# Cross-attention values and softmax sums in one TensorE pass, divided by query on VectorE

## The chip, the cores and the metric

The kernel runs on one core of one Trainium2 chip. The metric is the device time of one execution in microseconds (us); the number of a kernel is the median over its runs.

## The reference, cut to what matters

32 sequences of 128 tokens of width 128, with a context of the same shape, go through four blocks, each added to the residual stream: a gated cross-attention with rotary embedding and a distance bias (L0_xattn, 16 heads of 8), two layers of local attention and a gated feed-forward (L0_ffn), a masked cross-attention (L1_xattn, 16 heads of 8), and a mixture of 8 experts with 2 picked (L1_ffn). The change touches the two cross-attentions, at the last lines of this:

```python
scores = jnp.einsum('bhqd,bhkd->bhqk', Q, K) / math.sqrt(DK)
scores = jnp.where(mask == 0, jnp.float32(-1000000000.0), scores)
attn = jax.nn.softmax(scores, axis=-1)
out = jnp.einsum('bhqk,bhkd->bhqd', attn, V)
out = out.transpose(0, 2, 1, 3).reshape(query.shape[0], query.shape[1], D)
return out @ Wo.T + bo
```

The first block is alike, with a bias in place of the mask and a gate on the output.

## The kernel before, in words

The program is a list of stages: the first cross-attention (narrow_stage with first=True, tiles named n1_), twice a wide local attention (w_) and a feed-forward (m_), the second cross-attention (narrow_stage with first=False, tiles n2_; the profile writes n_ for both), and the experts (x_). Every engine runs through the same list of slots (slots_in_order, L1830). A cross-attention handles one sequence per slot in a software pipeline: at slot i its slot functions (vector L374, gpsimd L508, scalar L623, tensor L853) do each step for the sequence i minus a fixed lag. The order of the steps in a slot is written out by hand for each engine, and engines meet only at semaphores. The two cross-attentions have different orders. The first stage's slots run to 41 and its wide successor begins at slot 34; the second stage's last slots run beside the experts' first.

One sequence q goes this way. ScalarE normalizes it; TensorE turns it (turn_inputs, L693) into x_bank, a PSUM bank of 512 columns that many steps share; ScalarE takes it out; TensorE projects queries, keys (project, L712) and values (project_v, L723). The first scores (scores, L732) fill s_bank and q_low, each with 8 heads by 128 keys; VectorE takes their row maxima (row_max, L318, two reductions), and splits them into two bf16 parts (shifts, L325: lines 332 and 335). TensorE turns those (turn_shift, L775), ScalarE takes them out (take_shiftT, L581), and lowered_scores (L783) makes the scores a second time, with keys on the partitions, bias or mask first (L794 or L805), then the product (L810), then minus the maximum (L816). In the first stage turn_shift of the next sequence stands inside lowered_scores, right after the bias matmuls of L794 (L797). In the second stage turn_shift stands after values.

ScalarE's exponential (L588) turns the lowered scores into prob, 4 groups k of 4 heads v, [key, k, v, query]. TensorE then makes two things from prob for each sequence: values (L820) multiplies each of the 16 heads with the 32 columns of vm in which only that head's 8 values are not zero, and four heads v add up in the same 32 rows of y_bank; sums (L834) does the same with a constant table ones_of in place of vm, so that columns 128 to 255 of y_bank hold the softmax sum of each head, repeated over its 8 rows. Both are 16 fp32 matmuls of 128x32 weights with 128 moving columns, which the profile counts as 32 each. The last matmul of sums signals pv_ready. VectorE's divide (L338) takes the reciprocal of the 128x128 sums (L341) and multiplies (L344) into attT, and outputs (L842) multiplies attT with the output weights into y_bank's columns 256 and up. ScalarE's gate (take_gate, L598, first stage only) and VectorE's take_output (L347) follow.

The order around the change, on TensorE: in the first stage scores(i-2), turn_inputs(i), values(i-4), project_v(i-1), sums(i-4), lowered_scores(i-3), outputs(i-4), project(i); in the second scores(i-2), project(i-1), project_v(i-1), outputs(i-5), lowered_scores(i-3), values(i-4), turn_output(i-12), turn_shift(i-2), sums(i-4), turn_inputs(i). turn_output (L760) serves the experts' router and also writes x_bank; ScalarE empties it with L608 and L610. turn_inputs(i) of the second stage waits for shiftT_ready of i-2 (L586) and, from i = 12 on, for zT_ready (L608) and logits_ready (L610) of the same slot. On VectorE in the first stage: row_max twice, shifts (i-2), divide(i-4), add_gated and z_moments (i-5), moments(i+5), take_output(i-4), rotate(i). In the second: row_max, take_output(i-5), row_max, shifts(i-2), moments, z_moments, divide(i-4), and behind it what the experts' router has in that slot.

take_v (L570) copies the values of a sequence into vm, one of VM buffers (3 in the first stage, 4 in the second), and waits for pv_ready of q - VM. The rest of vm is zeroed once per stage by GpSimd (zeros, L419).

Of the kernel before, what the change touches and what calls it, by code (L numbers as in the profile page):

```python
# [50 lines left out]
_at = 0  # L51
for _name, _n in (("ident", P), ("rope_c", 2 * P), ("rope_s", 2 * P), ("ones_of", 4 * 32),
                  ("hmask", 4), ("xpos_c", 2 * WD), ("xpos_s", 2 * WD), ("iota", EXPERTS)):
    CF[_name] = slice(_at, _at + _n)
    _at += _n
# [48 lines left out]
def within(p, count):  # L104

    return not isinstance(p, int) or 0 <= p < count
# [8 lines left out]
def run_steps(eng, step, count, ahead, behind):  # L115
# [6 lines left out]
    for it in range(count - ahead, count + behind):  # L122
# [6 lines left out]
               "high_ready", "shift_ready", "shiftT_psum", "shiftT_ready", "shifted_ready", "exp_done",  # L129
               "pv_ready", "inv_ready", "att_ready", "ao_ready", "gate_ready", "ao_taken", "mix_step", "x_done",  # L130
               "z_stats_ready", "z_mv_ready", "z_moment_step", "z_moments_ready"]


def narrow_stage(nc, g, s, first):


# [12 lines left out]
    with ExitStack() as ctx:  # L149
# [18 lines left out]
        pick = cb[:, CB["pick"]].rearrange("p (v k) -> p v k", v=4)  # L168
        ones_of = cf[:, CF["ones_of"]].rearrange("p (v c) -> p v c", v=4)
        bias = cb[:, CB["bias"]].rearrange("p (r t k) -> p r t k", r=4, t=3)  # L170
# [24 lines left out]
        else:  # L195
            prob.insert(0, sb("prob0", [P, 4, 4, P]))
        inv_sum = [sb(f"inv_sum{u}", [P, P]) for u in range(2)]
        attT = [sb(f"attT{u}", [P, P]) for u in range(2)]
# [55 lines left out]
        def vector(dve):  # L254
# [70 lines left out]
            def shifts(q):  # L325
                u = q % 2
                by_group = lambda ap: ap.rearrange("p (a c) -> p a c", a=4)
                if q == 0:
                    dve.wait_ge(s["setup_zeros"], 5 if first else 5 + 6)
                wait(dve, "max_ready", q, 2, 2)  # L330
                wait(dve, "shiftT_psum", q - 2)
                dve.tensor_copy(by_group(shift[u][:, :])[:, :, 0:4],
                                by_group(negmax[u][:, :])).then_inc(s["high_ready"], 1)
                wait(dve, "high_ready", q)
                dve.tensor_tensor(by_group(shift[u][:, :])[:, :, 4:8], by_group(negmax[u][:, :]),
                                  by_group(shift[u][:, :])[:, :, 0:4], ALU.subtract).then_inc(s["shift_ready"], 1)

            def divide(q):  # L338
                u = q % 2
                wait(dve, "pv_ready", q)  # L340
                dve.reciprocal(inv_sum[u][:, :], y_bank[:, P:2 * P]).then_inc(s["inv_ready"], 1)  # L341
                wait(dve, "inv_ready", q)
                wait(dve, "ao_ready", q - 2)
                dve.tensor_tensor(attT[u][:, :], y_bank[:, 0:P], inv_sum[u][:, :], ALU.mult).then_inc(  # L344
                    s["att_ready"], 1)

# [65 lines left out]
        def gpsimd(pool):  # L412
# [6 lines left out]
            def zeros():  # L419
                if not first:  # L420

                    pool.wait_ge(g["wide"]["z_done"], LAYERS * NSEQ)
                for u in range(2):
                    pool.memset(shift[u][:, :], 0.0).then_inc(s["setup_zeros"], 1)
                for u in range(VM):
                    pool.memset(vm[u][:, :, :], 0.0).then_inc(s["setup_zeros"], 1)

            minus_half = g["minus_half"]
# [102 lines left out]
        def scalar(act):  # L531
# [38 lines left out]
            def take_v(q):  # L570
                if q == 0:
                    act.wait_ge(s["setup_zeros"], 5 if first else 5 + 6)
                wait(act, "v_psum", q)
# [92 lines left out]
        def tensor(pe):  # L666
# [153 lines left out]
            def values(q):  # L820
# [6 lines left out]
                wait(pe, "exp_done", q, 4, 4)  # L827
                wait(pe, "ao_taken" if first else "x_done", q - 1)
                for v in range(4):
                    for k in range(4):  # L830
                        pe.matmul(y_bank[32 * k:32 * k + 32, 0:P], vm[q % VM][:, k, 32 * v:32 * v + 32], prob[u][:, k, v, :],  # L831
                                  start=(v == 0), stop=(v == 3), skip_group_check=True)

            def sums(q):  # L834
                u = q % 2
                for v in range(4):
                    for k in range(4):
                        last = pe.matmul(y_bank[32 * k:32 * k + 32, P:2 * P], ones_of[:, v, :], prob[u][:, k, v, :],  # L838
                                         start=(v == 0), stop=(v == 3), skip_group_check=True)
                last.then_inc(s["pv_ready"], 1)  # L840
# [12 lines left out]
            def slot(i):  # L853
                if i == 0 and not first:
                    set_up()
                if first:
# [6 lines left out]
                    if within(i - 1, NSEQ):  # L863
                        project_v(i - 1)
                    if within(i - 4, NSEQ):
                        sums(i - 4)
                    if within(i - 3, NSEQ):
# [9 lines left out]
                else:  # L877
# [13 lines left out]
                    if within(i - 2, NSEQ):  # L891
                        turn_shift(i - 2)
                    if within(i - 4, NSEQ):
                        sums(i - 4)
                    if within(i, NSEQ):
# [1111 lines left out]
def constants():  # L2007
# [16 lines left out]
    cf[:, CF["hmask"]] = dim[:, None] // ND % 4 == variant  # L2024
    cf[:, CF["ones_of"]] = np.repeat(np.eye(4), ND, 1).reshape(1, 4 * 32)

# [57 lines left out]
```

## Time and profile before

| | |
|---|---|
| median of 3 runs | 1457.91 us (1453.72 to 1458.64) |
| the profiled execution | 1464.13 us |
| its span, first to last instruction | 1462.3 us |
| mean granted TensorE clock | 0.98 of full |
| busy: TensorE matmul / VectorE / ScalarE / GpSimd | 93% / 72% / 65% / 47% of the span |
| matmuls of values (L831) and sums (L838) | 2048 records each, 69.7 and 70.9 us busy |

In the timeline a row gives start (us from the span's start), length in us, engine, line, operation, output<-inputs, shapes and a count; merged instructions of one line share a row. PE is the matmul, PEld the weight load. In brackets stands the idle time of the engine before the row and what ended it.

### The profile page before, as it was taken

The numbers are of one execution on the slowest core, as the hardware profiler recorded it, in microseconds if no ns is written. First come the engines' busy times: TensorE is split into PE (matmuls) and PEld (weight loads), VectorE is DVE, ScalarE is ACT, GpSimd is POOL, SyncE is SP. The second block draws the span as 40 slices with busy tenths as digits, with TensorE's granted clock in tenths as the row PEclk, the third lists the DMA queues.
The fourth block names the chain that finished last, engine by engine and source line by source line (L and its number), as shares of the span: only waits on it lengthen the run. The fifth ranks groups of instructions, "written<-read, shape, count | busy, mean of one in ns | idle before, by whom it ended". The sixth has DMA issues, their size and how long they took to land. (4 is left out here: it accounts for less than half of the span.)

```text
span 1462.3 us, 42159 instructions
## 1 busy us (share of the span) xinstructions
PE 1364.2 (93%) x16630; PEld 962.0 (66%) x16630; DVE 1059.5 (72%) x2489; ACT 944.1 (65%) x2499; POOL 687.0 (47%) x841
## 2 busy tenths in 40 slices
PE   4999999879999998897999999979989999989999
PEld 3677777547776776564677777755556666657776
DVE  4788888578888887574888888857646667656665
ACT  2455555479888887334888888843456776755533
POOL 4454544289888886114788888822112111100000
PEclk9999999999999999899999999989989999999999
DMA  8200000000000000000000000002200000000000
GB/s 230 70 3 4 4 3 3 3 1 4 6 5 5 5 5 5 4 1 1 1 5 5 5 5 5 5 7 60 59 2 2 3 3 3 2 3 8 16 15 22
DMA packets 36436, 21.88 MB, mean 15 GB/s; under 512 B 13149, under 2 KB 35218, under 8 KB 35986
## 3 DMA queue, kind: packets, MB, share of 16 engines
q1 hardware_dynamic: 36242, 19.19, 5.1%
q8 instruction: 134, 2.20, 0.6%
q14 instruction: 60, 0.49, 0.1%
HBM read 12.91 MB, written 2.10 MB: 10 GB/s over the span
## 5 line engine op out<-in xcount | busy, mean ns | idle before, releaser
L1179 ACT ACTIVATE w_prob_l<-w_score_bank_l,w_bias_l,w_inv_norm_l 128x128 f32<-128x128 f32 x512 | 226.1, 471 | 5.6 <-DVE w_bias_l L1041 5.5
L1108 POOL TENSOR_TENSOR w_half_turn_l<-w_raw_l,w_rot_s_l 128x256 f32<-128x256 f32 x256 | 203.9, 826 | 45.1 <-ACT w_raw_l L1151 45.1
L1125 POOL TENSOR_TENSOR w_inv_norm_l<-w_clipped_l,minus_half 128x16 f32<-128x16 f32 x64 | 204.3, 3192 | 5.7 <-ACT w_prob_l L1179 0.6
L1037 DVE TENSOR_REDUCE w_negmax_l<-w_score_bank_l 128x8 f32<-128x1024 f32 x64 | 78.4, 1225 | 81.8 <-PE w_score_bank_l L1274 81.8
L1231 PE MATMUL w_qk_bank_l<-w_qkv,w_hT_l 128*128 128x512 f32 x256 | 124.3, 609 | 10.5 <-DVE w_rot_l L1016 6.9
L322 DVE TENSOR_REDUCE n_negmax<-n_q_low 128x8 f32<-128x1024 f32 x64 | 78.3, 1224 | 47.5 <-PE n_q_low L756 47.3
L1179 ACT ACTIVATION_READ_ACCUMULATOR w_prob_l<-w_score_bank_l,w_bias_l,w_inv_norm_l 128x1 f32 x512 | 112.5, 220 | 0.0
L341 DVE RECIPROCAL n_inv_sum<-n_y_bank 128x128 f32<-128x128 f32 x64 | 61.3, 958 | 69.4 <-PE n_y_bank L838 68.2
L595 ACT ACTIVATE n_prob<-n_q_low 128x512 f32<-128x512 f32 x128 | 72.7, 595 | 50.4 <-PE n_q_bank L816 50.4
L1702 DVE SCALAR_TENSOR_TENSOR x_all<-x_y,x_weight,x_all 128x128 f32<-128x128 f32 x256 | 72.1, 344 | 44.7 <-PE x_y L1812 44.4
L439 POOL TENSOR_SCALAR n_var_eps<-n_mv 128x8 f32<-128x8 f32 (+1 forms) x16 | 3.2, 200 | 206.5 <-DVE n_mv L306 176.7
L1114 POOL TENSOR_TENSOR w_prob_l<-w_prob_l,w_inv_sum_l 128x512 f32<-128x512 f32 x64 | 67.0, 1046 | 69.3 <-DVE w_inv_sum_l L1048 69.3
L1749 ACT ACTIVATE x_hg<-x_hid,e_b 128x512 f32<-128x512 f32 x72 | 49.1, 687 | 70.4 <-PE x_hid L1785 70.4
L1812 PEld LDWEIGHTS x_y<-e_w,x_hg 128*128 128x128 f32 x576 | 76.1, 192 | 26.7 <-issue 25.6
L1307 PEld LDWEIGHTS w_out_bank_l<-w_o,w_attT_l 128*128 128x128 f32 x512 | 69.0, 198 | 31.4 <-issue 27.8
L1016 DVE TENSOR_TENSOR w_rot_l<-w_qk_bank_l,w_rot_c_l 128x512 f32<-128x512 f32 x128 | 81.7, 677 | 6.4 <-ACT w_square_l L1155 6.4
L1151 ACT ACTIVATE w_raw_l<-w_qk_bank_l 128x1024 f32<-128x1024 f32 x64 | 65.6, 1025 | 25.4 <-PE w_qk_bank_l L1231 25.3
L756 PEld LDWEIGHTS n_s_bank<-n_qk,n_qm 32*128 32x128 f32 x1024 | 66.3, 194 | 23.4 <-issue 20.1
L756 PE MATMUL n_s_bank<-n_qk,n_qm 32*128 32x128 f32 x1024 | 78.0, 292 | 3.8 <-DVE n_fixed L262 2.2
L1489 ACT ACTIVATE m_gel_l<-m_gate_l,m_b 128x512 f32<-128x512 f32 (+1 forms) x48 | 32.9, 685 | 75.2 <-PE m_gate_l L1536 74.0
L1297 PE MATMUL w_v_bank_l<-w_probT_l,w_value_l 128*64 128x128 f32 x1024 | 71.8, 284 | 9.7 <-DVE w_probT_l L1065 3.1
L565 ACT ACTIVATE n_qm<-n_x_bank,n_q_bias,n_q_gain 128x128 f32<-128x128 f32 x128 | 48.1, 457 | 50.6 <-PE n_x_bank L729 50.6
(230 smaller groups left out, 4082.2 us busy)
## 6 DMA issues: line engine op xcount, KB each, us to landing
mask<-in_mask SPq DMA_DIRECT2D x4, 512.0 KB, 7.0
out<-x_all SPq DMA_DIRECT2D x8, 256.0 KB, 2.3
before<-z_all SPq DMA_DIRECT2D x16, 127.0 KB
x_all<-in_x SPq DMA_DIRECT2D x3, 512.0 KB, 7.1
ctx_all<-in_ctx SPq DMA_DIRECT2D x3, 512.0 KB, 7.0
w_qkv<-in_L_ffn_wqkv SPq DMA_DIRECT2D x2, 768.0 KB
e_w<-in_L_ffn_w SPq DMA_DIRECT2D x2, 512.0 KB
mask<-neg_mask SPq DMA_DIRECT2D x2, 512.0 KB, 5.4
```

The lines of the kernel that those rows point to most:

```text
L322: dve.tensor_reduce(negmax[q % 2][:, at:at + 8], bank[:, :].rearrange("p (h k) -> p h k", h=8), AX.X, ALU.max, negate=True).then_inc(s["ma ...
L595: act.activation(prob[u][:, k, :, :].rearrange("p v t -> p (v t)"), q_bank[k], ACT.Exp).then_inc(s["exp_done"], 1)
L756: last = pe.matmul(first_scores[b][:, P * v:P * v + P], qm[u][rows32, v, :], qk[u][rows32, 1, :], start=first, stop=True, skip_group_check ...
L1016: last = dve.tensor_tensor(by_head(rot[u]), by_head(qk_bank), rot_c[:, a, :].unsqueeze(1).broadcast_to([P, WH, WD]), ALU.mult)
L1037: dve.tensor_reduce(negmax[u][:, :], score_bank[:, :].rearrange("p (h k) -> p h k", h=WH), AX.X, ALU.max, negate=True).then_inc(s["max_rea ...
L1108: last = pool.tensor_tensor(half(half_turn, t), half(raw, 1 - t), table, ALU.mult)
L1125: pool.tensor_tensor(inv_norm[u][:, :], clipped[u][:, :], g["minus_half"][:, 0:2 * WH], ALU.pow).then_inc(s["inv_norm_ready"], 1)
L1179: last = act.activation(prob[u][:, slot, :], score_bank[:, slot * P:(slot + 1) * P], ACT.Exp, scale=inv_norm[u][:, head:head + 1], bias=bi ...
L1231: last = pe.matmul(qk_bank[:, IN * a:IN * (a + 1)], hT[q % 3][:, :], wqkv[:, IN * a:IN * (a + 1)], start=True, stop=True)
L1297: last = pe.matmul(v_bank[row:row + WD, col:col + P], value[q % 3][:, h, :], probT[q % 2][:, 4 * (h % 2) + h // 2, :], start=True, stop=True)
L1702: last = dve.scalar_tensor_tensor(out=x, in0=y[k % 3][:, j, :], scalar=weight[:, GROUP * t + j, e:e + 1], in1=x, op0=ALU.mult, op1=ALU.add)
L1812: last = pe.matmul(y[k % 3][:, j, :], hg[k % 3][:, j * P:(j + 1) * P], w2[:, e, :], start=(e < E), stop=True)
```

## The change

values now gives its two products in one pass. Between the 8 value columns of a head and the zeros of vm stands a column of ones (written once per stage by GpSimd), and the 32-column window of a head is moved so that only two heads v share 32 rows: head v mod 2 has rows 16 (v mod 2) to +7 for its values and row +8 for its sum. The heads v = 0, 1 go to y_bank's columns 0 to 127, v = 2, 3 to 128 to 255. sums is gone, pv_ready is signalled by the last matmul of values, and the constant table ones_of (128 columns) is no longer loaded. divide has four dependent steps on VectorE in place of two, each behind a semaphore of its own: turn the 32x32 blocks of y_bank's 256 columns into SBUF (now queries are on the partitions), reciprocal of 16 sums, multiply 128x128, turn the 32x32 blocks back into attT.

```diff
             def divide(q):
-                u = q % 2
+
+                sums = by_query[:, :].rearrange("p (x c) -> p x c", c=16)[:, :, ND]
+                halves = by_query[:, :].rearrange("p (r b h c) -> p r b h c", r=2, b=4, h=2)[:, :, :, :, 0:ND]
+                inverse = inv_sum[:, :].rearrange("p (r b h) -> p r b h", r=2, b=4).unsqueeze(4).broadcast_to(
+                    [P, 2, 4, 2, ND])
                 wait(dve, "pv_ready", q)
-                dve.reciprocal(inv_sum[u][:, :], y_bank[:, P:2 * P]).then_inc(s["inv_ready"], 1)
+                dve.transpose(by_query[:, :], y_bank[:, 0:2 * P]).then_inc(s["by_query_ready"], 1)
+                wait(dve, "by_query_ready", q)
+                dve.reciprocal(inv_sum[:, :], sums).then_inc(s["inv_ready"], 1)
                 wait(dve, "inv_ready", q)
+                dve.tensor_tensor(att[:, :].rearrange("p (b r h c) -> p r b h c", r=2, b=4, h=2), halves, inverse,
+                                  ALU.mult).then_inc(s["divided"], 1)
+                wait(dve, "divided", q)
                 wait(dve, "ao_ready", q - 2)
-                dve.tensor_tensor(attT[u][:, :], y_bank[:, 0:P], inv_sum[u][:, :], ALU.mult).then_inc(
-                    s["att_ready"], 1)
+                dve.transpose(attT[q % 2][:, :], att[:, :]).then_inc(s["att_ready"], 1)
...
                 for u in range(VM):
                     pool.memset(vm[u][:, :, :], 0.0).then_inc(s["setup_zeros"], 1)
+                pool.wait_ge(s["setup_zeros"], 5 if first else 8 + 6)
+                for u in range(VM):
+
+                    pool.memset(vm[u][:, :, :].rearrange("p a (v c) -> p a v c", v=4)[:, :, :, ND:ND + 1],
+                                1.0).then_inc(s["setup_zeros"], 1)
...
                 for v in range(4):
+                    at = 40 * v - 16 * (v % 2)
                     for k in range(4):
-                        pe.matmul(y_bank[32 * k:32 * k + 32, 0:P], vm[q % VM][:, k, 32 * v:32 * v + 32], prob[u][:, k, v, :],
-                                  start=(v == 0), stop=(v == 3), skip_group_check=True)
-
-            def sums(q):
-                u = q % 2
-                for v in range(4):
-                    for k in range(4):
-                        last = pe.matmul(y_bank[32 * k:32 * k + 32, P:2 * P], ones_of[:, v, :], prob[u][:, k, v, :],
-                                         start=(v == 0), stop=(v == 3), skip_group_check=True)
+                        last = pe.matmul(y_bank[32 * k:32 * k + 32, P * (v // 2):P * (v // 2) + P],
+                                         vm[q % VM][:, k, at:at + 32], prob[u][:, k, v, :],
+                                         start=(v % 2 == 0), stop=(v % 2 == 1), skip_group_check=True)
                 last.then_inc(s["pv_ready"], 1)
```

Both calls of sums in the tensor slots are taken out; the counts of setup_zeros that divide's and take_v's neighbours wait for grow with the memsets of the ones.

## Rows read from the trace of the kernel before

**Rows 1.** Busy time in stretches of the two cross-attentions (length, PE, PEld, DVE, ACT, POOL, PEclk, DMA, GB/s)
```profile
140.00:240.00 100.00, 99.77 (x2351) 72.76 (x2351) 85.47 (x210) 56.42 (x139) 51.30 (x94) 1.00 0.01 4
1200.00:1310.00 110.00, 105.07 (x2107) 71.98 (x2110) 73.42 (x213) 74.44 (x216) 11.28 (x28) 1.00 0.01 3
```
**Rows 2.** Timeline of one slot of the first stage, TensorE, VectorE
```profile
182.53 0.23 PE L781 MATMUL n_s_bank<-consts_bf,n_shift 128*128 128x128 bf16 x1
...
186.50 0.28 PE L756 MATMUL n_q_low<-n_qk,n_qm 32*128 32x128 f32 x2
...
186.84 1.23 DVE L322 TENSOR_REDUCE n_negmax<-n_q_low 128x8 f32<-128x1024 f32 x1 [0.45 <-PE n_q_low L756]
...
187.08 1.08 PE L831 MATMUL n_y_bank<-n_prob,n_vm 128*32 128x128 f32 x32
...
188.51 1.08 PE L838 MATMUL n_y_bank<-n_prob,consts_f 128*32 128x128 f32 x32
...
189.44 0.18 DVE L335 TENSOR_TENSOR n_shift<-n_negmax,n_shift 128x16 bf16<-128x16 f32 x1
...
189.52 0.41 PE L794 MATMUL n_q_low<-consts_bf 32*32 32x512 bf16 x8
...
189.66 0.96 DVE L341 RECIPROCAL n_inv_sum<-n_y_bank 128x128 f32<-128x128 f32 x1
...
190.37 0.23 PE L781 MATMUL n_s_bank<-consts_bf,n_shift 128*128 128x128 bf16 x1
...
190.65 0.29 DVE L344 TENSOR_TENSOR n_attT<-n_y_bank,n_inv_sum 128x128 f32<-128x128 f32 x1
...
191.83 0.28 PE L845 MATMUL n_y_bank<-n_rows,consts_bf 96*128 96x256 bf16 x1
```
**Rows 3.** Timeline of the wide stage: a ScalarE copy and the weight load behind it
```profile
499.90 1.06 ACT L1169 ACTIVATE w_qkT_l<-w_turn_bank_l 128x1024 f32<-128x1024 f32 x1
...
501.01 0.21 PEld L1267 LDWEIGHTS w_score_bank_l<-consts_bf 128*128 128x128 bf16 x2 [0.29 <-ACT w_qkT_l L1169]
```
**Rows 4.** Groups by shape: line, engine, operation, count | busy us, mean ns | idle before
```profile
L838 PE MATMUL n_y_bank<-n_prob,consts_f 128*32 128x128 f32 x2048 | 70.9, 280 | 0.0
...
L341 DVE RECIPROCAL n_inv_sum<-n_y_bank 128x128 f32<-128x128 f32 x64 | 61.3, 958 | 69.4 <-PE n_y_bank L838 68.2
...
L344 DVE TENSOR_TENSOR n_attT<-n_y_bank,n_inv_sum 128x128 f32<-128x128 f32 x64 | 18.7, 291 | 2.2
...
L314 DVE TENSOR_TENSOR n_turned<-n_x_bank,consts_f 128x256 f32<-128x256 f32 x32 | 13.6, 425 | 19.7 <-PE n_x_bank L720 19.6
...
L1053 DVE RECIPROCAL w_inv_sum_l<-w_row_sum_l 128x4 f32<-128x4 f32 x64 | 10.5, 163 | 7.2 <-ACT w_prob_l L1179 7.2
```
**Rows 5.** Timeline of the second stage, a slot before the router joins
```profile
1113.74 0.28 ACT L586 ACTIVATE n_shiftT<-n_x_bank 128x128 bf16<-128x128 bf16 x1
...
1114.64 0.33 PE L708 MATMUL n_x_bank<-consts_f,n_z_in 128*128 128x128 f32 x1
```
**Rows 6.** Timeline of the second stage, a slot with the router's copies
```profile
1150.24 0.22 PE L781 MATMUL n_x_bank<-consts_bf,n_shift 128*128 128x128 bf16 x1
...
1150.82 0.18 ACT L610 ACTIVATE x_logits<-n_x_bank 128x8 f32<-128x8 f32 x1
...
1151.40 0.33 PE L708 MATMUL n_x_bank<-consts_f,n_z_in 128*128 128x128 f32 x1
```
**Rows 7.** Timeline of the second stage, behind a slot with the router's work on VectorE
```profile
1232.24 0.40 PE L805 MATMUL n_q_low<-neg_maskT,consts_bf 64*64 64x512 bf16 x2 [1.21 <-DVE n_negmax L322]
```
**Rows 8.** Timeline of the second stage's last slots
```profile
1307.31 0.23 PE L845 MATMUL n_y_bank<-n_rows,consts_bf 96*128 96x128 bf16 x1 [1.41 <-DVE n_attT L344]
...
1315.96 1.94 PE L838 MATMUL n_y_bank<-n_prob,consts_f 128*32 128x128 f32 x32
```
**Rows 9.** Timeline of GpSimd at the start
```profile
3.05 1.77 POOL L426 MEMSET n_vm<- 128x640 f32 x3
7.19 0.20 POOL L439 TENSOR_SCALAR n_var_eps<-n_mv 128x8 f32<-128x8 f32 x1 [2.37 <-DVE n_mv L301]
```

More of the change, by code:

```diff
@@ L51 @@
 _at = 0
-for _name, _n in (("ident", P), ("rope_c", 2 * P), ("rope_s", 2 * P), ("ones_of", 4 * 32),
+for _name, _n in (("ident", P), ("rope_c", 2 * P), ("rope_s", 2 * P),
                   ("hmask", 4), ("xpos_c", 2 * WD), ("xpos_s", 2 * WD), ("iota", EXPERTS)):
@@ L129 @@
                "high_ready", "shift_ready", "shiftT_psum", "shiftT_ready", "shifted_ready", "exp_done",
-               "pv_ready", "inv_ready", "att_ready", "ao_ready", "gate_ready", "ao_taken", "mix_step", "x_done",
+               "pv_ready", "by_query_ready", "inv_ready", "divided", "att_ready", "ao_ready", "gate_ready", "ao_taken", "mix_step", "x_done",
                "z_stats_ready", "z_mv_ready", "z_moment_step", "z_moments_ready"]
@@ L168, in narrow_stage @@
         pick = cb[:, CB["pick"]].rearrange("p (v k) -> p v k", v=4)
-        ones_of = cf[:, CF["ones_of"]].rearrange("p (v c) -> p v c", v=4)
         bias = cb[:, CB["bias"]].rearrange("p (r t k) -> p r t k", r=4, t=3)
@@ L196, in narrow_stage @@
             prob.insert(0, sb("prob0", [P, 4, 4, P]))
-        inv_sum = [sb(f"inv_sum{u}", [P, P]) for u in range(2)]
+        by_query, inv_sum, att = sb("by_query", [P, 2 * P]), sb("inv_sum", [P, 16]), sb("att", [P, P])
         attT = [sb(f"attT{u}", [P, P]) for u in range(2)]
@@ L328, in shifts @@
                 if q == 0:
-                    dve.wait_ge(s["setup_zeros"], 5 if first else 5 + 6)
+                    dve.wait_ge(s["setup_zeros"], 8 if first else 8 + 10)
                 wait(dve, "max_ready", q, 2, 2)
@@ L571, in take_v @@
                 if q == 0:
-                    act.wait_ge(s["setup_zeros"], 5 if first else 5 + 6)
+                    act.wait_ge(s["setup_zeros"], 8 if first else 8 + 10)
                 wait(act, "v_psum", q)
@@ L864, in slot @@
                         project_v(i - 1)
-                    if within(i - 4, NSEQ):
-                        sums(i - 4)
                     if within(i - 3, NSEQ):
@@ L892, in slot @@
                         turn_shift(i - 2)
-                    if within(i - 4, NSEQ):
-                        sums(i - 4)
                     if within(i, NSEQ):
@@ L2024, in constants @@
     cf[:, CF["hmask"]] = dim[:, None] // ND % 4 == variant
-    cf[:, CF["ones_of"]] = np.repeat(np.eye(4), ND, 1).reshape(1, 4 * 32)
     idx = np.arange(0, WD, 2, dtype=f)
```

## The prediction

> **What bounds the kernel now.** I read the page first: TensorE's matmuls are busy 93% of the span, so work taken off TensorE can pay. Then the busy time by stretch for the two cross-attentions, since only they change: in the middle of the first, TensorE is busy 99.8 of 100 us at the full granted clock (2.4 GHz), VectorE 85.5; in the second 105.1 of 110 and 73.4 [rows 1]. So TensorE bounds both, but in the first VectorE is close behind. Then the timeline of single slots, because what a removed matmul is worth is decided by what TensorE waits for next. In the first stage turn_shift comes every 190.37 - 182.53 = 7.84 us [rows 2], and the bracketed waits on TensorE's rows are absent: it is never late for anybody.
>
> **What goes.** The 32 records of sums start at 188.51 and the next TensorE work, L794, at 189.52 [rows 2]: 1.01 us per sequence. For 2 stages of 32 sequences that is 64 x 1.01 = 65 us, the saving if nothing else were late. (The 70.9 us busy of L838 [rows 4] count the pipeline's tail, which lies under the next matmuls.) values keeps its 32 records of the same shape; nothing there gets longer. Now what is late next, stage by stage.
>
> **First stage, slots 4 to 33.** Everything after sums would move up by 1.01: L794 to 188.51, turn_shift from 190.37 to 189.36. But turn_shift waits for the second bf16 part of the maxima, L335, which ends at 189.44 + 0.18 = 189.62 [rows 2]. That end hangs on the scores: the last L756 ends at 186.78, the first reduction starts at 186.84, and the four VectorE steps to L335 follow with no gap; divide stands behind them, so none of this moves. From the end of an instruction to the weight load that waited for it are 0.05 us (a ScalarE copy ends at 500.96, the load starts at 501.01) [rows 3]; I take the same for VectorE. So turn_shift starts at 189.67 and gains 0.70, not 1.01: TensorE stands for 0.31 us. Today it has a margin of 0.70, and sums is what fills it.
>
> Next, outputs (L845) waits for att_ready. It stands 191.83 - 190.37 = 1.46 behind turn_shift [rows 2], so at 191.13. divide starts at 189.66 as today, since it queues behind L335, though pv_ready now comes with the end of values. Today it takes 190.94 - 189.66 = 1.28. The new chain, call it D: the turn of 256 PSUM columns as the elementwise row of that shape from PSUM, 0.43 (L314); the reciprocal of 16 columns between 0.163 for 4 and 0.958 for 128, linear: 0.163 + 12 x 6.4 ns = 0.24; the multiply 0.29 as L344; the turn back of 128 columns as the elementwise row of that width, 0.29 [rows 4]. Between dependent VectorE steps lie 0.03 us (189.66 + 0.96 to 190.65) [rows 2]: three gaps, 0.10. D = 0.43 + 0.24 + 0.29 + 0.29 + 0.10 = 1.35. attT is ready at 191.01, the load can start at 191.06: in time by 0.07. No row shows a VectorE turn. Its bounds: a turn can't be had for nothing, so D is at least 0.24 + 0.29 + 0.10 = 0.63, at which nothing changes, since L335 binds anyway; at the most it costs per column what the reciprocal costs, 958 ns for 128, so 1.9 and 0.96, and D = 3.5. I take the elementwise price because a turn reads and writes each element once, like L314. Of D, only what is above 1.42 is paid, in each of the 30 slots: (D - 1.42) x 30.
>
> VectorE as a whole: 85.5 us busy in 100 / 7.84 = 12.8 slots are 6.70 per slot [rows 1], plus 0.07 for the longer divide, against a new slot of 7.14. It holds, narrowly; ScalarE and GpSimd have room, and ScalarE's take_v, which with three buffers waits for pv_ready, is released earlier. Term: 30 x 0.70 = **21.0 us**. Slots 34 and 35 have no turn_shift; there the path is values, sums, divide, outputs: 1.01 - 0.07 each, partly beside the wide stage's start. I count 1 us for both.
>
> A rule speaks against the new divide. Row first: independent VectorE steps follow each other without the 0.03 us, dependent ones do not, and each step carries a fixed part (128 columns take 291 ns, 256 take 425 [rows 4], so some 0.16 us lie outside the columns). The Trainium skill (VectorE: DVE Perf Modes, Rules for kernel authors) says the same more strictly: the pipe drains after each operation, so keep the number of operations small; going from two to four is what it warns of. By rows and rule alike that costs D its growth, and by the sum above this growth fits before outputs.
>
> The same page (The three transpose paths) gives a VectorE turn of 128x128 bf16 as 311 ns, in blocks of 32x32 only; no run here shows one. As an estimate from it, with 133 ns for 128 more columns, D would be 1.39, and the sum the same.
>
> **Second stage.** Here sums stands between turn_shift and turn_inputs, and turn_inputs waits for ScalarE to empty x_bank. In slots 4 to 11: L586 ends at 1114.02, plus 0.05 is 1114.07, against 1114.64 now [rows 5]: 0.57 gained, 8 x 0.57 = 4.6. In slots 12 to 31 the router's copies L608 and L610 must end too: 1150.82 + 0.18 + 0.05 = 1151.05 against 1151.40 [rows 6]: 0.35 gained, 20 x 0.35 = 7.0. So the other 0.66 of sums becomes a wait for ScalarE. This wait hangs on turn_shift itself (1150.24), so it recurs however fast the rest is. Slots 32 to 35 have no turn_inputs. Slot 32 gains 1.0. In 33 and 34 outputs waits for attT by 1.41 [rows 8]; sums leaves that path, divide grows by 0.07, and so 0.95 each. The last sums runs at the lower clock, 1.94 us long [rows 8], about 1.9 gained. Together 4.8. Last, twice in the stage the router's VectorE work behind divide makes the row maxima late: 1.21 of idle TensorE before L805 [rows 7], with smaller ones in the slot ahead. divide now follows values and is done over a us earlier relative to TensorE, so I count 1.2 x 2 = 2.4. Sum: 4.6 + 7.0 + 4.8 + 2.4 = **18.8 us**. divide itself has room here; its next reader is outputs of the following slot.
>
> **Edits with one answer.** The ones cost GpSimd three, then four, small memsets. As full ones they would be 1.77 for three, and 2.37 of idle follow them at the start [rows 9]: nothing, and nothing in the second stage, where they come long before the first value. 64 KB less constants: up to 0.3 us, counted at 0.
>
> Total 21.0 + 1 + 18.8 = 40.8, say 41 us. Against the profiled execution's own 1464.13 that is 1423; that execution is 6.2 above the median of the runs, 1457.91, so the prediction is 1417.
>
> **The rivals.**
> 1. *The turns are dearer* (D from 1.5 to 2.5). For it: no row shows one, fp32 may go at half pace. Twice the column time for both turns adds 0.40 us (384 columns of 1.04 ns): D = 1.75, 0.33 x 30 = 10 us, time 1427; with D = 2.2, 1440. Chance 0.2.
> 2. *The whole 65 us* come out: 1393. Only if L335 and ScalarE's copies are not waited for where the code says they are. Against it: the waits stand in the code and the times in the rows. Chance 0.05.
> 3. *The second stage gives nothing*, the freed time turning into waits for ScalarE: 22 us, 1436. Against it: ScalarE idles a third of that stage [rows 1]. Chance 0.08.
> 4. *Slower*: the divide chain takes over the first stage. Its place is before L845; break-even where (D - 1.42) x 30 = 41, D = 2.8. At the reciprocal's pace (D = 3.5) the stall is 2.1 x 30 = 62 and the time 1479. Against it: a turn does no arithmetic. Chance 0.04.
> 5. *It doesn't do what it says*: moving the windows makes values longer by what sums had, or a D near 2.8 cancels. Time 1458. Chance 0.02.
>
> **How the numbers follow.** The forecast has the rest, 0.61, with its own range 1409 to 1425 (the 0.05 of latency in 58 slots, the tails, the router). The range reaches over most of rivals 1 and 3 and stops short of 2 and 4: 1404 to 1436. A measurement of this kernel can tell about 0.3% (4.4 us) from no change. Faster: the forecast and rivals 1 to 3, 0.94; within 0.3%: 0.02; slower 0.04.
>
> **What would show it.** L838 gone, L831 with 2048 records of the same length. In the first stage turn_shift every 7.1 us with a wait of about 0.3 for L335, none before L845, and VectorE over 90% busy. In the second a wait of 0.2 to 0.9 before L708 for L610 or L586. Two VectorE turns near 0.43 and 0.29. The prediction is wrong if L845 waits for attT in every slot, if turn_shift does not wait, or if a slot of the first stage takes under 7.0 or over 7.3 us.

## The result and the profile after

The changed kernel takes 1424.95 us (median of 4 runs, 1423.23 to 1427.82) against 1458.28 us (4 runs, 1453.72 to 1460.66): ratio 0.9768, 95% interval 0.9746 to 0.9789. A later measurement gave 1424.74 against 1458.87, ratio 0.9770 (0.9750 to 0.9791). The prediction was 1417, range 1404 to 1436, faster with 0.94. Sign and mechanism held; the time is 8 us longer than predicted. Its profiled execution took 1423.23 (span 1421.4), and that is 40.9 below the profiled execution of before, as the sum of 40.8 had it. The medians, however, lie only 33.3 to 34.1 apart. Both have to be explained, and the agreement of 40.9 with 40.8 will turn out to be luck.

The page of the kernel after, its busy times. TensorE has 67 us less busy time and 2048 matmuls fewer than before (1364.2 and 16630); VectorE's busy time has hardly moved (1059.5), in a shorter span:

```profile
span 1421.4 us, 38198 instructions
...
PE 1297.0 (91%) x14582; PEld 904.0 (64%) x14582; DVE 1060.6 (75%) x2617; ACT 943.5 (66%) x2499; POOL 689.1 (48%) x848
```

The busy time by stretch in the same two stretches as [rows 1] (length, PE, PEld, DVE, ACT, POOL, granted clock, DMA share, GB/s):

```profile
140.00:240.00 100.00, 94.63 (x2088) 66.70 (x2080) 90.34 (x247) 61.44 (x152) 56.09 (x101) 1.00 0.01 3
1200.00:1310.00 110.00, 100.56 (x1430) 68.54 (x1430) 74.41 (x257) 75.10 (x198) 7.98 (x20) 1.00 0.02 4
```

In [rows 1] TensorE had 99.8 of 100 us in the first stage; now it idles 5.4 of 100, and VectorE works 90.3. The granted clock is full in both, so none of this is a change of clock.

The groups of the kernel after (busy us, mean ns of one, idle before). These four VectorE rows are the new divide, where [rows 4] had two; the last is TensorE's reader of the result:

```profile
L346 DVE STREAM_TRANSPOSE n_by_query<-n_y_bank 128x256 f32<-128x256 f32 x64 | 28.5, 446 | 19.9 <-PE n_y_bank L847 19.9
...
L350 DVE TENSOR_TENSOR n_att<-n_by_query,n_inv_sum 128x128 f32<-128x128 f32 x64 | 22.1, 346 | 2.2
...
L354 DVE STREAM_TRANSPOSE n_attT<-n_att 128x128 f32<-128x128 f32 x64 | 19.9, 311 | 2.2
...
L348 DVE RECIPROCAL n_inv_sum<-n_by_query 128x16 f32<-128x16 f32 x64 | 16.2, 254 | 2.2
...
L855 PE MATMUL n_y_bank<-n_rows,consts_bf 96*128 96x256 bf16 (+1 forms) x64 | 16.1, 252 | 5.6 <-DVE n_attT L354 5.6
```

The turns cost 446 and 311 ns where 0.43 and 0.29 were estimated, the reciprocal of 16 columns 254 where 0.24. One mean stands out: the multiply has 346 ns, though the row it was priced by, L344 in [rows 4], has 291.

The timeline of the first stage says why. L336 is the old L335, L795 the old turn_shift (L781), L855 the old outputs (L845). First a plain slot, then the next one, in which GpSimd is late:

```profile
178.72 0.18 DVE L336 TENSOR_TENSOR n_shift<-n_negmax,n_shift 128x16 bf16<-128x16 f32 x1
178.81 0.44 DVE L346 STREAM_TRANSPOSE n_by_query<-n_y_bank 128x256 f32<-128x256 f32 x1
178.96 0.23 PE L795 MATMUL n_s_bank<-consts_bf,n_shift 128*128 128x128 bf16 x1 [0.28 <-DVE n_shift L336]
...
179.58 0.29 DVE L350 TENSOR_TENSOR n_att<-n_by_query,n_inv_sum 128x128 f32<-128x128 f32 x1
179.91 0.31 DVE L354 STREAM_TRANSPOSE n_attT<-n_att 128x128 f32<-128x128 f32 x1
...
180.41 0.10 PEld L855 LDWEIGHTS n_y_bank<-n_rows,consts_bf 96*128 96x128 bf16 x1
...
186.09 0.23 PE L795 MATMUL n_s_bank<-consts_bf,n_shift 128*128 128x128 bf16 x1 [0.24 <-DVE n_shift L336]
...
186.70 0.72 POOL L511 TENSOR_TENSOR n_qk<-n_turned 128x256 f32<-128x256 f32 x1
186.72 0.85 DVE L350 TENSOR_TENSOR n_att<-n_by_query,n_inv_sum 128x128 f32<-128x128 f32 x1
187.50 1.04 POOL L519 TENSOR_TENSOR n_qm<-n_qk,consts_f 128x512 f32<-128x512 f32 x1
187.60 0.31 DVE L354 STREAM_TRANSPOSE n_attT<-n_att 128x128 f32<-128x128 f32 x1
187.84 0.85 DVE L371 SCALAR_TENSOR_TENSOR n_mix<-n_gate,n_mix 128x128 f32<-128x128 f32 x1
187.97 0.28 PE L855 MATMUL n_y_bank<-n_rows,consts_bf 96*128 96x256 bf16 x1 [0.36 <-DVE n_attT L354]
```

turn_shift to turn_shift is 186.09 - 178.96 = 7.13, against 7.84 in [rows 2]: the predicted 0.70, with the predicted wait for L336. The divide chain runs from 178.81 to 179.91 + 0.31 = 180.22, D = 1.41, and TensorE loads for L855 at 180.41 without a wait. In the next slot L350 takes 0.85 in place of 0.29, attT ends at 187.91 and L855 waits; so does all that hangs on VectorE, and that slot is 8.08 long (186.09 to 194.17). Its end is late for one more reason: the next L336 too, which also has two inputs in SBUF, takes 0.43 in place of 0.18, beside GpSimd's L505:

```profile
193.62 0.46 POOL L505 TENSOR_TENSOR n_doubled<-n_xn,x_all 128x128 f32<-128x128 f32 x1
...
193.69 0.43 DVE L336 TENSOR_TENSOR n_shift<-n_negmax,n_shift 128x16 bf16<-128x16 f32 x1
```

It happens six times, in every fourth slot: four slots of 8.05 to 8.09, one pair of 7.84 and 7.38, one of 7.65, together 5.2 us beyond 7.14. There GpSimd forms the row statistics of a group of four (L457 and L472, 1.65 and 1.01 us) ahead of its two steps of the slot, an addition (L511) and a product with a mask (L519). The kernel before had the same order on GpSimd, and 7.84 in nearly every slot. The pair of 7.84 and 7.38 is a case of its own: the 7.84 comes from a pause of TensorE inside L808, for which no releaser is found, and the collision behind it then adds only 0.24:

```profile
127.44 0.39 PE L808 MATMUL n_q_bank<-consts_bf 32*32 32x512 bf16 x2 [0.64 <-issue]
```

Such a pause stands in the same slot of e1 (0.64 us), e5 (0.49) and most other runs below; its cause stays open. e4, whose first stage is the same code, has no such pause, and its six collisions alone come to 5.2 us beyond 7.14.

Second stage, timeline of a slot with the router's copies, which answers to [rows 6], and the wait of all such slots from the view of waits (us, times, longest):

```profile
1130.66 0.18 ACT L624 ACTIVATE x_logits<-n_x_bank 128x8 f32<-128x8 f32 x1
...
1131.00 0.14 PEld L722 LDWEIGHTS n_x_bank<-consts_f,n_z_in 128*128 128x128 f32 x1 [0.85 <-issue]
...
1131.03 0.30 PE L722 MATMUL n_x_bank<-consts_f,n_z_in 128*128 128x128 f32 x1 [0.73 <-ACT x_logits L624]
```
```profile
PE n_x_bank L722 <- ACT x_logits L624: 14.0, 19, 0.8
```

TensorE stands 0.73 us in each of these slots before turn_inputs (L722, the old L708), as foreseen. Slots are 6.75 long where they were 7.26, and 7.32 where they were 7.56. From the end of the copy (1130.84) to the load lie 0.16, not the 0.05 of [rows 3].

The balance by stage, from the starts of three TensorE instructions: the first matmul of the wide stage at 266.7 (before: 287.1), the second stage's first turn_shift at 1044.7 (1067.9), the experts at 1280.1 (1321.1). So the first stage gave 20.4 us, the second 41.0 - 23.2 = 17.8, and 2.8 came between the two, in code that is the same.

### The profile page after: what moved, and what is told of

It reads as the page before. It is cut to its first block and busy times, and to the rows that moved or that the text cites. A ratio compares the mean times of both kernels' runs of the same rounds, so it can differ in the third digit from the quotient of the medians.

```text
span 1421.4 us, 38198 instructions
## 1 busy us (share of the span) xinstructions
PE 1297.0 (91%) x14582; PEld 904.0 (64%) x14582; DVE 1060.6 (75%) x2617; ACT 943.5 (66%) x2499; POOL 689.1 (48%) x848
## 5 line engine op out<-in xcount | busy, mean ns | idle before, releaser
L1755 ACT ACTIVATE x_hg<-x_hid,e_b 128x512 f32<-128x512 f32 x72 | 48.9, 687 | 68.6 <-PE x_hid L1791 68.5
L1818 PE MATMUL x_y<-e_w,x_hg 128*128 128x128 f32 x576 | 79.9, 275 | 0.1
L1280 PEld LDWEIGHTS w_score_bank_l<-w_qkT_l 64*128 64x128 f32 x1024 | 62.6, 188 | 27.1 <-issue 27.1
```

Source lines behind the costliest of these rows:

```text
L1818: last = pe.matmul(y[k % 3][:, j, :], hg[k % 3][:, j * P:(j + 1) * P], w2[:, e, :], start=(e < E), stop=True)
```

## The experiments

Theory A is the prediction's: the first stage's slot hangs on L336 and then on attT, the second's on the loop of TensorE and ScalarE through x_bank. The rival B to it is VectorE's or ScalarE's throughput, or that sums really was worth its 1.01 us.

**e1: the old divide without sums.** Left out: the softmax sums; the reciprocal is taken of the values, at the same cost.

```diff
-                dve.reciprocal(inv_sum[u][:, :], y_bank[:, P:2 * P]).then_inc(s["inv_ready"], 1)
+                dve.reciprocal(inv_sum[u][:, :], y_bank[:, 0:P]).then_inc(s["inv_ready"], 1)
...
-                    if within(i - 4, NSEQ):
-                        sums(i - 4)
```

> The kernel before with the 32 matmul records of sums left out in both stages and its two-step divide kept; the reciprocal is taken of the values, so the softmax sum is left out of the result. Theory A (the four VectorE steps from the scores to L335 hold turn_shift in the first stage, ScalarE's copies out of x_bank hold turn_inputs in the second, and of the new divide only the collisions with GpSimd in every fourth slot cost anything): turn_shift every 7.14 to 7.20 us in the first stage with no slots of 8.1, 6.75 and 7.32 in the second, about 1418 us, 7 below the changed kernel. Theory B (the other part of the 65 us is eaten by the four-step divide): with the old divide all of it comes out, slots of 6.8 and 6.5, about 1393 us.

Measured: 1420.35 us (4 runs), ratio 0.9725 (0.9703 to 0.9747). The timeline of one slot:

```profile
176.06 0.23 PE L781 MATMUL n_s_bank<-consts_bf,n_shift 128*128 128x128 bf16 x1 [0.24 <-DVE n_shift L335]
...
183.20 0.23 PE L781 MATMUL n_s_bank<-consts_bf,n_shift 128*128 128x128 bf16 x1 [0.24 <-DVE n_shift L335]
```

7.14 again, with the same wait. Second-stage slots are 6.75 and 7.31 to 7.32. So the new slot length comes from sums being gone and from nothing in the new divide, and even with divide at its old price only 39 of the 65 us come out. It is 4.6 us below the changed kernel: every fourth slot is 7.55 here, not 8.08, and its divide step L344, whose first input is in PSUM, has a mean of 0.29 over all 64. VectorE's timeline in one of the long slots:

```profile
182.97 0.18 DVE L335 TENSOR_TENSOR n_shift<-n_negmax,n_shift 128x16 bf16<-128x16 f32 x1
183.06 0.95 DVE L341 RECIPROCAL n_inv_sum<-n_y_bank 128x128 f32<-128x128 f32 x1
...
184.64 1.08 DVE L365 SCALAR_TENSOR_TENSOR x_all<-n_mix,n_doubled 128x128 f32<-128x128 f32 x1
```

So the old kernel's add_gated (L365, two SBUF inputs, 0.29 otherwise) collides here too: what sums had hidden comes out even with the old divide. The same rows show that the reciprocal starts 0.09 ahead of L335's end (183.06 against 183.15). In [rows 2] it started 0.04 behind that end, and 0.07 behind the last matmul of sums (188.51 + 1.08): there it was held by sums, not by VectorE's own queue.

**e2: the new divide with TensorE's old work.** values is issued a second time where sums stood, in both stages; pass_over is the body of values.

```diff
+            def again(q):
+                last = pass_over(q)
                 last.then_inc(s["pv_ready"], 1)
...
+                    if within(i - 4, NSEQ):
+                        again(i - 4)
```

> The changed kernel with its 32 matmul records of values done a second time where sums stood, so that only the divide differs from the kernel before; nothing is left out. Theory A: slots of 7.84 and 7.26 to 7.56 as before, outputs has 0.8 us of margin for attT, more than a collision with GpSimd adds (0.57), so 1456 to 1462 us. Theory B: 20 us or more slower than before.

Measured: 1462.03 us (10 runs), ratio 1.0013 (0.9999 to 1.0027). Slots are 7.84, 7.26 and 7.56 as before. The four-step divide alone costs nothing that can be told from zero; all of the gain is the removed pass. Groups of e2:

```profile
L346 DVE STREAM_TRANSPOSE n_by_query<-n_y_bank 128x256 f32<-128x256 f32 x64 | 28.8, 450 | 69.8 <-PE n_y_bank L851 68.6
...
L350 DVE TENSOR_TENSOR n_att<-n_by_query,n_inv_sum 128x128 f32<-128x128 f32 x64 | 19.2, 300 | 2.2
```

Here VectorE waits 68.6 us for the second pass of values, and L350's mean is 300 ns, 0.39 us at the most: with TensorE as slow as before, the multiply and GpSimd's late steps hardly meet.

**e3: by_query in PSUM.** The first turn writes to a free part of y_bank, so that the multiply has one input in PSUM.

```diff
-  by_query = sb("by_query", [P, 2 * P])
+  by_query = y_bank[:, 2 * P:4 * P]
```

> The changed kernel with by_query in the free columns 256 to 511 of y_bank (PSUM) in place of SBUF, so that the multiply L350 has one input from PSUM and one from SBUF, as L344 had. If two SBUF inputs are what makes VectorE wait for GpSimd in every fourth slot: L350 is 0.29 in all slots, outputs (L855) waits nowhere, the slots of 8.08 shrink by 0.4 or more, and the time is 1420 to 1423. If any VectorE step beside a GpSimd one is slowed: L350 still up to 0.86 and the time unchanged, 1425, or above it where a turn into PSUM costs more than one into SBUF.

Measured: 1424.16 us (5 runs), ratio 0.9756 (0.9735 to 0.9776): not told from the changed kernel. The timeline of the slot that was 8.08 (all lines after L336 are one or more higher; L375 is the second step of add_gated, L520 the old L519):

```profile
186.19 0.29 DVE L351 TENSOR_TENSOR n_att<-n_y_bank,n_inv_sum 128x128 f32<-128x128 f32 x1
...
186.75 0.31 DVE L372 SCALAR_TENSOR_TENSOR n_mix<-n_gate,n_mix 128x128 f32<-128x128 f32 x1
...
187.00 1.04 POOL L520 TENSOR_TENSOR n_qm<-n_qk,consts_f 128x512 f32<-128x512 f32 x1
187.10 1.09 DVE L375 SCALAR_TENSOR_TENSOR x_all<-n_mix,n_doubled 128x128 f32<-128x128 f32 x1
```

The multiply is 0.29 in all 64 cases and L855 no longer waits. But GpSimd's L520 now holds L375, and VectorE is late by 0.80 there. Most of the stall was moved, not removed: these slots are 7.56 to 7.66 long, those beside them mostly 7.28. They did shrink by the 0.4 that was expected; the time expected with it, 1420 to 1423, was missed.

**e4: second stage in another order.** TensorE turns the output and the shift ahead of values, and ScalarE takes both copies ahead of the two first exponentials. So the copies of x_bank run beside values.

```diff
-  values(i - 4)
   turn_output(i - 12)
   turn_shift(i - 2)
+  values(i - 4)
   turn_inputs(i)
```

> The changed kernel with one order changed in the second stage: TensorE does turn_output and turn_shift before values, and ScalarE takes shiftT and the router's two copies before the first two exponentials, so that values lies where sums lay, over ScalarE's copies. Theory A: the wait before L722 (0.73 for L624, 0.46 for L600) goes, 20 slots gain 0.6 and 8 gain 0.46: slots of 6.7 and 6.3 us, about 1410 us. Rival: something else of the slot (the row maxima, ScalarE's sum of work, exponentials that come later) holds the second stage right behind it: gain under 4 us.

Measured: 1413.82 us (5 runs), ratio 0.9683 (0.9662 to 0.9703). Timeline of a slot with the router's copies:

```profile
1121.85 0.22 PE L795 MATMUL n_x_bank<-consts_bf,n_shift 128*128 128x128 bf16 x1
1121.99 1.08 PE L847 MATMUL n_y_bank<-n_prob,n_vm 128*32 128x128 f32 x32
...
1122.43 0.18 ACT L624 ACTIVATE x_logits<-n_x_bank 128x8 f32<-128x8 f32 x1
...
1123.01 0.33 PE L722 MATMUL n_x_bank<-consts_f,n_z_in 128*128 128x128 f32 x1
```

The copy ends at 1122.61, while values still runs, and L722 comes at 1123.01 without a wait. Slots are 6.40 and 6.60 (6.75 and 7.32), so in the router's slots the wait of 0.73 was worth 0.72. This shows where the rest of sums had gone in the second stage. The gain is 11 us where 15 were expected. Part of the difference is the router: the slots around its two stalls are 7.10 and 8.05 long here, 3.9 us beyond 6.60 in both, where the changed kernel had 0.55 beyond 7.32. The kernel before, in which divide came as late behind turn_shift, had 3.7 beyond 7.56.

**e5: GpSimd's group work out of the way.** VectorE's row moments come one sequence earlier in the first stage, and GpSimd's group moments behind its two steps L511 and L519 of the slot.

```diff
-                    if within(i + 5, NSEQ):
-                        moments(i + 5)
+                    if i == -5:
+                        moments(0)
+                    if within(i + 6, NSEQ):
+                        moments(i + 6)
...
                         lay_out_q(i - 1)
+                    if within(i + 5, NSEQ) and (i + 5) % GROUP == GROUP - 1:
+                        group_moments((i + 5) // GROUP)
```

> The kernel after, with the row moments of the queries taken on VectorE one sequence earlier in the first stage and GpSimd's group moments (1.65 + 1.01 us every fourth slot) behind its two per-slot additions instead of ahead of them. Theory A (the slots of 8.08 us exist because the group moments push GpSimd's two additions under VectorE's product of the division and its add_gated, which take 0.85 instead of 0.29 beside them): the every-fourth slots fall from 8.08 towards 7.14, 7 x 0.5 to 0.95 = 3.5 to 6.6 us, 1418 to 1421. Rival B (the group moments themselves, or whatever VectorE step comes beside them next, keep the slot long; experiment e3 moved the collision on by one step): 1423 to 1426, no gain, with another step at 0.85 or more.

Measured: 1421.61 us (5 runs), ratio 0.9738 (0.9718 to 0.9758), 3.3 below the changed kernel's median with overlapping intervals. The trace is clearer. The groups of e5:

```profile
L350 DVE TENSOR_TENSOR n_att<-n_by_query,n_inv_sum 128x128 f32<-128x128 f32 x64 | 18.7, 292 | 2.2
...
L371 DVE SCALAR_TENSOR_TENSOR n_mix<-n_gate,n_mix 128x128 f32<-128x128 f32 x32 | 8.1, 254 | 0.0
```

Both steps are back at their undisturbed times (346 and 363 ns in the kernel after), the slots of 8.05 to 8.09 are gone (7.13 to 7.18 stand there; one slot of 7.69 is left, with TensorE's pause), and the wide stage starts at 261.4 in place of 266.7: 5.3 us earlier. Of these, 0.9 lie ahead of the first turn_shift (31.0 against 31.9), where executions of one kernel differ as much (30.9 in e10). The 28 slots behind the fill, in which the 5.2 lay, are 4.3 us shorter; most of the 0.9 left in them is the pause. So the lengthened slots come from where GpSimd's steps fall, theory A.

**e6b: the first turn twice.** One more turn of the 128x256 into a buffer that nobody reads, so that D grows and nothing else.

```diff
+  dve.transpose(turned_too, y_bank[:, 0:2 * P])
   dve.transpose(by_query, y_bank[:, 0:2 * P])
```

> The kernel after, with one more VectorE turn of the 128x256 values and sums ahead of the one that counts (into a buffer that nobody reads): the chain divide grows from 1.41 by 0.45 us to 1.86 and nothing else changes. Theory A (my prediction: in the first stage the chain is free only up to 1.42 us, and whatever it has beyond that is paid once in each of that stage's slots, as a wait of L856 for attT; the second stage's slots are set by the loop between TensorE and ScalarE and never see it): first stage slots 7.14 go to 7.3 to 7.6, 30 slots x 0.2 to 0.45 = 6 to 13 us over the kernel after's 1425, so 1431 to 1438; the second stage's slots stay 6.75 and 7.32. Rival B (VectorE, 92% busy in the first stage, is what bounds it, so the work is added in full in the first stage and the wait for attT isn't where it shows): 0.45 a slot in all 30, 1438 to 1440, and the wait before the key shift's turn grows rather than the one for attT. Rival C (the scheduling absorbs it: the reader of attT has slack that the chain's timeline hides): within 2 us of 1425.

Measured: 1434.15 us (4 runs), ratio 0.9816 (0.9796 to 0.9835), 9.2 above the changed kernel. Timeline and then groups:

```profile
182.30 0.44 DVE L347 STREAM_TRANSPOSE n_turned_too<-n_y_bank 128x256 f32<-128x256 f32 x1
182.66 0.41 DVE L348 STREAM_TRANSPOSE n_by_query<-n_y_bank 128x256 f32<-128x256 f32 x1
...
183.72 0.31 DVE L356 STREAM_TRANSPOSE n_attT<-n_att 128x128 f32<-128x128 f32 x1
...
184.08 0.10 PEld L857 LDWEIGHTS n_y_bank<-n_rows,consts_bf 96*128 96x128 bf16 x1 [0.30 <-DVE n_attT L356]
```
```profile
L857 PEld LDWEIGHTS n_y_bank<-n_rows,consts_bf 96*128 96x128 bf16 x64 | 6.2, 97 | 15.7 <-DVE n_attT L356 15.4
```

The two turns are independent and overlap by 0.08, so D is 184.03 - 182.30 = 1.73, 0.32 more. Plain slots are 7.33, 0.19 more; the weight load waits 15.4 us for attT over the run where it waited 7.0. So 0.13 of the 0.32 were free: the limit that the prediction put at 1.42 is near 1.54. Second-stage slots stay 6.75 and 7.32, except two with router work on VectorE (7.93 for 7.60). The first stage ends 7.2 us later, which is most of the 9.2; its 28 slots behind the fill hold 5.1 of it, 28 x 0.19 being 5.3. This is A; B would have shown 0.41 in each slot.

**e7: e4, and the first stage's turn_shift behind the self-attention's matmuls.**

```diff
-                    if q + 1 < NSEQ:
-                        turn_shift(q + 1)
...
+                if first and q + 1 < NSEQ:
+                    turn_shift(q + 1)
```

> The reordered second stage of e4, and in the first stage TensorE's turn of the shift behind the matmuls of the self-attention's projections instead of ahead of them. Theory A (each first-stage slot is bound by the wait of 0.24 us before the turn of the shift, and behind it, with 0.14 us or less to spare, by the wait for attT): the wait for the shift goes, L856's wait for attT appears, and the slots fall from 7.14 to 7.0, 30 x 0.14 = 4 us at most below e4's 1413.8: 1410 to 1414. Rival B (the scores of the next sequence, which need the turned shift, come later, and so the row maxima and with them the next shift): 0 to 10 us more, 1414 to 1424.

Measured: 1408.16 us (5 runs), ratio 0.9645 (0.9628 to 0.9661). Timeline:

```profile
177.14 0.23 PE L795 MATMUL n_s_bank<-consts_bf,n_shift 128*128 128x128 bf16 x1
...
177.45 0.31 DVE L354 STREAM_TRANSPOSE n_attT<-n_att 128x128 f32<-128x128 f32 x1
...
177.81 0.10 PEld L855 LDWEIGHTS n_y_bank<-n_rows,consts_bf 96*128 96x128 bf16 x1 [0.29 <-DVE n_attT L354]
```

The wait for the shift is gone, and attT binds: it ends at 177.76, the load follows 0.05 later. Plain slots are 6.94 to 7.04, 0.10 to 0.20 less, which agrees with a spare of 0.13. The first stage ends at 264.5 where e4's ends at 268.9: 4.3 us, of which 1.0 lies ahead of the first turn_shift; the 3.3 left are a little less than the 30 x 0.13 = 3.9 that the spare allows. The medians differ by 5.7, in runs on two different chips. Slots lengthened by GpSimd remain (7.9; one of 8.2 has TensorE's pause as well).

**e8 and e9: the parts together.** e8 is e4 with e5, e9 is e7 with e5.

> e4 and e5 together: the reordered second stage and the moved group moments. Theory A (they act in different stages, so their gains add): e4's 1413.8 less what e5 gains, 1407 to 1410 if e5 gains 4 to 6.6 us. Rival B (as for e5): 1413 to 1415.

Measured: 1409.81 us (5 runs), ratio 0.9658 (0.9639 to 0.9677). The first stage ends at 262.4 for e4's 268.9, with one slot of 8.21 left (TensorE's pause, 1.01 us here), and the 4.0 below e4 answer to the 3.3 of e5.

> e7 and e5 together: second stage reordered, turn of the shift behind the self-attention's matmuls, GpSimd's group moments behind its two additions. Theory A (what is left of the first stage's slots is the wait for attT, at about 6.95 us, and the long slots of e7 (7.9 to 8.2) come from GpSimd alone): all slots of the first stage at 6.95 to 7.0, 8 long ones x 0.9 = 5 to 7 us below e7's 1408.2 in that stage's own time, 1402 to 1405. Rival B (e5's gain came to 3.3 us of its 5.3 in the whole run, the rest went with the clock in the stages between): 1405 to 1408. Rival C (with the shift later, an addition of GpSimd collides in other slots all the same): 1408.

Measured: 1405.70 us (5 runs, 1400.76 to 1409.61), ratio 0.9635 (0.9609 to 0.9660). It has the lowest median of all, but its interval overlaps with e7's, and its runs scatter over 8.9 us. Its first stage ends at 258.8 (e7: 264.5, after: 266.7). Plain slots are 6.94 to 7.06; some stay long, 8.18 and 7.95 the longest. In the first of these TensorE's weight loads show 0.86 and 0.76 us of waiting that no releaser explains. That is left open. Against the kernel before e9 saves 53 us, 19 more than the change.

> The kernel after, unchanged, on the chip and beside the runs of e9, so that the two stand directly against each other: 1423 to 1427, slots 7.14 and every fourth 8.0 to 8.1 in the first stage, 6.75 and 7.32 in the second.

Measured beside e9: 1424.74 us (5 runs), ratio 0.9770 (0.9750 to 0.9791). Plain slots repeat to 0.01 us; the span of its profiled execution is 1426.8 where the first had 1421.4. Of these 5.4 us, 4.4 lie between the first stage's end and the second's first turn_shift (266.5 to 1048.8, against 266.7 to 1044.7), in code that no kernel here changes. Over the twelve profiles, that stretch is 776.8 to 782.3 us long. Against the profile of before (span 1462.3) this one is 35.5 us shorter, not 40.9: 20.6 in the first stage, 16.5 in the second, and 1.5 given back between them.

## Why the prediction was right, and where it was off

- **What goes, and the wait that follows it in the first stage: right.** 0.70 per plain slot and a standing time of 0.24 to 0.28 for L336 (predicted 0.31), with or without the new divide (e1).
- **D: right, 1.41 for 1.35.** Turns cost what elementwise rows of their width cost, 446 and 311 ns for 425 and 291. The Trainium skill's 311 ns for 128x128 bf16 (VectorE: DVE Perf Modes, The three transpose paths) holds to the digit for fp32 here.
- **"Of D, only what is above 1.42 is paid": the mechanism right, the limit off by 0.12.** e6b gives 1.54, and e7's spare of 0.10 to 0.20 agrees. The prediction let the chain start at 189.66, 0.04 behind L335's end, "since it queues behind L335"; there it had waited for sums (e1). The first turn doesn't depend on L336 and starts 0.09 ahead of its end (178.81 against 178.90).
- **"The multiply 0.29 as L344": this step failed.** It was priced by a row of the same width, but L344 has one input in PSUM and L350 has both in SBUF. In the 6 slots in which GpSimd's L511 runs at that time it takes 0.83 to 0.86. That makes D 1.96 there, above the limit, and add_gated behind it loses 0.60 more. The collisions, with the pause that hides one of them, cost the first stage 5.2 us in sum, and the 28 slots of e5, which takes them away and keeps the pause, are 4.3 shorter. Some of it is not the new divide's: e1, with the old one, still has slots of 7.55. The kernel before held the warning: its add_gated step L362, two SBUF inputs, took 765 to 770 ns in 6 cases against 283, hidden under the margin of 0.70 that sums had filled:

```profile
198.27 1.04 POOL L505 TENSOR_TENSOR n_qm<-n_qk,consts_f 128x512 f32<-128x512 f32 x1
...
198.69 0.77 DVE L362 SCALAR_TENSOR_TENSOR n_mix<-n_gate,n_mix 128x128 f32<-128x128 f32 x1
```

- **First stage in sum: 20.4 for 22, from errors that partly cancel.** From the first turn_shift to the last it shrank by 18.2 us. Of that the first three slots, in which the pipeline fills, gave 3.1 (24.97 to 21.89), where 0.70 each would be 2.1; 28 slots gave 28 x 0.70 = 19.6, less the 5.2, plus 0.7 by which the kernel before was longer than 7.84 in some. Behind the last turn_shift lie 2.4, where 1 was counted, and ahead of the first one 0.2 were lost.
- **Second stage: 17.8 for 18.8.** "0.57" was 0.51 and "0.35" was 0.24, since 0.10 and 0.16 us, not 0.05, lie between ScalarE's end and the load: 8 x 0.06 + 20 x 0.11 = 2.7 us less. The router's stalls gave about 3.1 where 2.4 were counted, the last slots the rest. That the 0.66 left of sums became a wait for ScalarE is shown by e4.
- **The 8 us between 1417 and 1425: the sum was too large for a typical execution, and it met the first pair of profiles by luck.** The sum was 40.8; the medians lie 34 apart. The median of before that it was taken from, 1457.91, came from 3 runs; the 33 runs of before beside the experiments have 1459.30, so 1.4 of the miss is the base. The other 6 to 7 are gain that isn't there. In the first pair of profiles the cross-attentions gave 20.4 + 17.8 = 38.2 and the stages between 2.8. In e10's profile, against the same one of before, they gave 20.6 + 16.5 = 37.1 and the stages between took back 1.5, in code that is the same: 35.5 in all, near the medians. So about 5 us of the 40.9 are the difference between two executions of one kernel. What is left, the 2 to 3 us between 37.1 and 34, stays open. One candidate stands on record: the mean granted clock was 0.982 over the 33 runs of before and 0.978 over the 9 of the changed kernel. No run tests whether the change causes this.
- **Rivals.** Dearer turns, the whole 65 us, a second stage without gain, a slower kernel and one without gain are all excluded by rows above. The mechanism of rivals 1 and 4 exists (e6b pays for D beyond its limit), with the point where it starts at 1.54.

## What to carry to other kernels

A pass taken off the busiest engine is worth its time only down to the next wait: look for that wait in a single slot of each stage before you multiply, and ask afterwards whether another order moves the wait beside the work that is left, which here gave another 11 us. A margin that disappears also uncovers what it was hiding: go through the longest, not the mean, cases of the steps that now lie on the path. Price an operation by a row whose operands lie in the same memories, not only by one of its size.

## What the runs showed of the hardware

VectorE steps with two SBUF inputs are held by a GpSimd step on large tiles that started before them. In all twelve cases of the first stage (6 of L350, 6 of L371) the step ends 0.14 to 0.16 us behind GpSimd's instruction (L511 ends at 187.42, L350 at 187.57; L519 at 188.54, L371 at 188.69); e3's L375 ends 0.15 behind L520. The same multiply with one input in PSUM took 0.29 in all 64 cases, beside the same GpSimd steps. It goes the other way too: in six other slots L350 keeps 0.29 to 0.34 us, and GpSimd's L502, which starts within 0.06 us of it, takes 0.55 to 0.59 for a usual 0.45:

```profile
201.88 0.59 POOL L502 TENSOR_SCALAR n_xn<-x_all,n_inv,n_offset 128x128 f32<-128x128 f32 x1
201.93 0.29 DVE L350 TENSOR_TENSOR n_att<-n_by_query,n_inv_sum 128x128 f32<-128x128 f32 x1
```

The Trainium skill (SBUF — State Buffer, Who interferes with whom) has this rule: an instruction of VectorE with two SBUF inputs reads the second through a port that it shares with GpSimd, contends with a GpSimd instruction that reads SBUF, and the order of issue decides which of the two is blocked. The trace agrees for the steps above, and the rule would have pointed at the step that the prediction missed. It does not fit one pair: L336, two SBUF inputs, lies wholly inside GpSimd's L472 in six slots and takes its usual 175 ns there. L472 is a power of only 4 columns that takes 1.01 us; why L336 isn't held beside it was not tested.

A VectorE turn of 32x32 blocks in fp32 costs 311 ns for 128x128 from SBUF and 446 ns for 128x256 from PSUM, and a second, independent turn starts 0.08 us before the first one's record ends.
